# Pair 1 of a 32-sequence pipeline by split operands, with a reordered opening, weight splitting schedule and last block

## The chip, the cores and the metric

One core of one Trainium2 chip. The time is the device time of one execution in microseconds; the kernel before ran three times, 877.86, 878.02 and 879.75 us, median 878.02. A profiled execution is a fourth one. TensorE (PE) multiplies matrices, VectorE (DVE), ScalarE (ACT) and GpSimd (POOL) work on elements, SyncE (SP) issues nearly all DMAs. Each engine runs its instructions in its written order and waits on semaphores by hand.

## The reference

x is [32, 128, 512] in float32: 32 sequences of 128 tokens. Four residual stages follow one another:

1. Attention pooling. scores = v . tanh(x W1 + b1); per sequence a mask of one of three kinds (before, after, all but itself); softmax, pooling of x, division by the count of unmasked positions; added to x.
2. Adapter, one of 7 by sequence. z = relu(x Wd + bd); y = x + z Wu + bu; layer norm of y with gain and bias; added to x.
3. Reaction and diffusion: zX times the second difference along features, zY times the one along tokens, zR x (1 - x); added to x.
4. Mixture. h = gelu(x W1 + b1), 2048 wide; 384 output columns by a shared W2, 128 by one of 8 experts; added to x.

Everything is float32.

## The kernel before

**Pairs and steps.** Sequences are worked in 16 pairs (256 tokens); s or p is a pair, j its half, k = 2s + j the sequence. `opening()` does stages 1 to 3 of pair 0 ("front" work). Then `step(p, front)` does stage 4 of pair p over 16 blocks t of 128 hidden features and, spread over the same blocks, the front of pair p + 1. Step 0 and step 1 are written out, the steps 2 to 13 or 14 are a hardware loop, and the last has no front. `STEADY` says at which t a piece stands: pt (the softmax weights turned and copied) at 4 and 6 for j = 0 and 1, pool at 5 and 7, up at 7 and 9, norm at 8 and 10, q (reaction on ScalarE) at 9 and 11, react at 11 and 13, mix (the additions of the stencil into x3) at 12 and 14.

**Split operands.** A product in plain fp32 takes TensorE several passes. A split product rounds each operand to a form that takes one pass (hi) and keeps the rest (lo), and adds hi x hi, hi x lo and lo x hi. ScalarE casts hi, VectorE subtracts for lo. Stage 4 is always split: `mlp_in(p, t)` is 12 products of 256 columns (L1051), `mlp_out(p, t)` 4 with h_hi (L1072) and 2 with h_lo (L1077) of 512 columns. TensorE's order in a step is `mlp_in(t)`, `front_piece(t)`, `mlp_out(t - 1)`. ScalarE's `hidden` makes h_hi (L542) and the full gelu (L544), VectorE's `hidden` h_lo (L802). The poolings (`plain_pool`, L1137) and up projections (`plain_up`, L1142) of pairs 0 and 1 are plain fp32; from pair `SPLIT_FROM` = 2 on they are `split_product` (L1128, L1130, L1132), for which ScalarE makes `wide_hi` of x (`split_x`) and of the up matrix (`split_up`, L587), `side_hi` of the weights (`round_weights`) and of z (`bottleneck`), and VectorE the lo parts (`split_wide_lo` L774, `split_side_lo` L778).

**Weights.** w1 and w2 with the first pair's experts (w2e) are loaded in 8 groups of two blocks (`load_weights(g)`, semaphore w_in[g]): group 0 to 5 in SP's opening, 6 and 7 at t = 0 and 1 of step 0. They are split once, in the opening and in step 0: `HI_BLOCKS` = {t: block} says behind which t ScalarE casts two blocks of w1 and of w2e (`split_weights_hi`, L529 and L530), `W1_LO_BLOCKS` and `W2_LO_BLOCKS` where VectorE subtracts (L758 and L764). From t = 11 on the second pair's experts are split too (`FIRST_SPLITS`, L534 and L769).

**SP's order in the opening**, behind weights 3: up matrix, up bias and gain of sequence 2; expert bias (be); weights 4; b2; x of pair 1 (`load_x_after(1)`); weights 5. In step 0: weights 6 and 7; be of pair 1 at t = 4, once `residual(0)` is done; at t = 6 lnb of sequence 3 once `base(1, 0)` is done, then its up matrix, once `up_done` says that the one before in the same buffer was used, then the down matrix of sequence 4.

**x3.** It holds pair 0's stage 3 result until GpSimd's `residual(0)` (at t = 2; it waits for b2 and be) has added the output biases to it into res, four operations (L500, L501). Then VectorE's `base(s, j)` (L857: pooled x plus the norm bias) overwrites it. `add_up_bias` (L863) and `moments` follow the up projection; GpSimd's `root` (L485) gives the reciprocal deviation; `scale` (L879) and `normalise` (L887) make x2 in xt, GpSimd's `neighbours` (L489) adds its left and right neighbours. `react` (L897), `add_columns` (L904) and `add_rows` (L911, L914) make x3. TensorE's `turn_x3(s, j)` (L1120) turns it in t = 15, ScalarE and VectorE split the turned form, and the next step's `mlp_in(s, 0)` reads it.

## Time and profile before

| | |
|---|---|
| median of three runs | 878.02 us |
| profiled execution | 877.2 us |
| its span, first to last instruction | 875.1 us |
| TensorE's mean granted clock | 0.999 of full speed |
| busy: PE, PEld, DVE, ACT, POOL | 864.4, 779.7, 622.3, 463.7, 108.5 us |
| DMA | 126.72 MB, mean 145 GB/s |

PE is TensorE's matmuls, PEld its weight loads, which run beside them. Busy time of different engines overlaps, so the shares don't add up to the span. A timeline row begins with the start in us from the span's start and the duration; in square brackets stands the idle time of the engine just before it and what ended it. The durations of neighbouring instructions of one engine overlap a little, so the distance between two starts is what an instruction takes of its engine.

### The profile page before, as it was taken

How to read it: one execution, taken by the hardware profiler on the slowest of the kernel's cores; microseconds unless marked ns; L12 is line 12 of the kernel's file. 1: busy time of each engine (PE TensorE's matmuls, PEld its weight loads, DVE VectorE, ACT ScalarE, POOL GpSimd, SP SyncE). 2: the span in 40 equal slices, each digit the busy share in tenths (PEclk: the TensorE clock that was granted, in tenths of full speed). 3: DMA queues.
4: the chain of work that ended last, by engine and by line, in shares of the span. 5: the costliest groups of instructions: out<-in, count | busy, mean ns of one | idle time of the engine just before them, and what ended most of it. 6: DMA issues, size and time to landing. Idle time of an engine off the chain costs nothing.

```text
span 875.1 us, 18926 instructions
## 1 busy us (share of the span) xinstructions
PE 864.4 (99%) x5520; PEld 779.7 (89%) x5520; DVE 622.3 (71%) x1300; ACT 463.7 (53%) x990; POOL 108.5 (12%) x143
## 2 busy tenths in 40 slices
PE   8999999999999999999999999999999999999998
PEld 6779999899999999999999998999999999998997
DVE  6889577676876868678685776758768686776721
ACT  2775645555555554645556455555555546455432
POOL 1030111101111100111001111011111001110100
PEclk9999999999999999999999999999999999999999
DMA  8995453544436355363544635444363563633300
GB/s 279 327 286 174 117 173 108 170 140 125 146 115 196 102 140 165 110 187 107 147 137 128 173 108 168 137 126 145 117 195 103 140 162 114 187 105 106 102 2 24
DMA packets 150547, 126.72 MB, mean 145 GB/s; under 512 B 17334, under 2 KB 118326, under 8 KB 150522
## 3 DMA queue, kind: packets, MB, share of 16 engines
q1 hardware_dynamic: 149690, 126.10, 48.3%
q10 hardware_dynamic: 832, 0.33, 0.1%
q8 instruction: 11, 0.18, 0.1%
q14 instruction: 14, 0.11, 0.1%
HBM read 102.26 MB, written 8.39 MB: 126 GB/s over the span
## 4 chain that ended last, share of the span: by engine, by line
PE 94%; SPq 3%; DMA 1%; issue 1%; ACT 0%; DVE 0%; DVEq 0%
PE h_ps L1051 41%; PE acc L1072 27%; PE acc L1077 13%; PE turn L1103 3%; PE sc L1206 2%; SPq L313 1%; DMA w2e_raw<-in_we 1%; PE sc L1114 1%; PE wide L1128 1%; PE turn L1128 1%; PE turn L1120 1%; PE wide L1120 1%; PE wide L1132 1%; PE wide L1130 1%; PE turn L1130 1%
## 5 line engine op out<-in xcount | busy, mean ns | idle before, releaser
L542 ACT ACTIVATE h_hi<-h_ps,cols 128x256 fp32r<-128x256 f32 x196 | 93.3, 476 | 292.9 <-PE h_ps L1051 292.8
L802 DVE TENSOR_TENSOR h_lo<-h_ps,h_hi 128x256 fp32r<-128x256 f32 x256 | 107.9, 421 | 175.8 <-ACT h_ps L544 173.7
L1072 PE MATMUL acc<-w2e_hi,h_hi 128*128 128x512 f32 x512 | 212.5, 415 | 0.0
L1072 PE MATMUL acc<-w2e_lo,h_hi 128*128 128x512 f32 x512 | 201.9, 394 | 0.0
L1051 PEld LDWEIGHTS h_ps<-x3T_hi,w_hi 128*128 128x128 f32 x1024 | 155.6, 189 | 19.8
L1051 PE MATMUL h_ps<-x3T_hi,w_lo 128*128 128x256 f32 x1024 | 164.6, 283 | 0.0
L1051 PE MATMUL h_ps<-x3T_lo,w_hi 128*128 128x256 f32 x1024 | 164.5, 283 | 0.0
L1051 PE MATMUL h_ps<-x3T_hi,w_hi 128*128 128x256 f32 x1024 | 163.1, 282 | 0.0
L1077 PE MATMUL acc<-w2e_hi,h_lo 128*128 128x512 f32 x512 | 158.8, 391 | 0.0
L544 ACT ACTIVATE h_ps<-h_ps,cols 128x256 f32<-128x256 f32 x256 | 114.7, 448 | 55.5 <-PE h_ps L1051 49.0
L1051 PEld LDWEIGHTS h_ps<-x3T_lo,w_hi 128*128 128x128 f32 x1024 | 141.1, 192 | 0.0
L1051 PEld LDWEIGHTS h_ps<-x3T_hi,w_lo 128*128 128x128 f32 x1024 | 140.9, 191 | 0.1
L1077 PEld LDWEIGHTS acc<-w2e_hi,h_lo 128*128 128x128 f32 x512 | 96.0, 188 | 22.3 <-DVE h_lo L802 0.4
L769 DVE TENSOR_TENSOR w2e_lo<-w2e_raw,w2e_hi 128x512 fp32r<-128x512 f32 x120 | 106.0, 884 | 6.3 <-ACT w2e_hi L534 6.2
L1072 PEld LDWEIGHTS acc<-w2e_lo,h_hi 128*128 128x128 f32 x512 | 97.0, 190 | 14.0 <-issue 0.7
L1072 PEld LDWEIGHTS acc<-w2e_hi,h_hi 128*128 128x128 f32 x512 | 96.9, 189 | 13.3 <-issue 0.7
L534 ACT CAST w2e_hi<-w2e_raw 128x512 fp32r<-128x512 f32 x120 | 74.4, 620 | 0.0
L500 POOL TENSOR_TENSOR res<-x,b_sb 128x384 f32<-128x384 f32 x32 | 33.6, 1049 | 321.9 <-DMA out_x<-res 303.3
L485 POOL TENSOR_TENSOR rstd<-vpe,half 128x1 f32<-128x1 f32 x32 | 19.6, 613 | 318.9 <-DVE vpe L874 318.9
L774 DVE TENSOR_TENSOR scratch<-xt,scratch 128x512 fp32r<-128x512 f32 x28 | 28.3, 1010 | 20.4 <-ACT scratch L566 20.4
L489 POOL TENSOR_TENSOR ya<-xt 128x510 f32<-128x510 f32 x31 | 32.1, 1036 | 82.3 <-DVE xt L887 82.3
L800 DVE CAST h_hi<-h_ps 128x256 fp32r<-128x256 f32 x60 | 25.1, 418 | 9.8 <-ACT h_ps L544 9.7
(174 smaller groups left out, 1002.2 us busy)
## 6 DMA issues: line engine op xcount, KB each, us to landing
w2e_raw<-in_we SPq DMA_DIRECT2D x256, 128.0 KB, 2.3
scratch<-xt SPq DMA_DIRECT2D x60, 224.0 KB, 3.4
xt<-in_x SPq DMA_DIRECT2D x16, 512.0 KB, 3.5
out_x<-res SPq DMA_DIRECT2D x32, 256.0 KB, 2.1
lnb_sb<-in_lnb SPq DMA_DIRECT2D x31, 256.0 KB, 4.3
uw_sb<-in_uw SPq DMA_DIRECT2D x31, 256.0 KB, 4.8
ub_sb<-in_ub SPq DMA_DIRECT2D x31, 256.0 KB, 3.7
lng_sb<-in_lng SPq DMA_DIRECT2D x31, 256.0 KB, 4.4
```

The source lines that it names most:

```text
L489: pool.tensor_tensor(ya[:, j, 1:D - 1], xt[:, j, 0:D - 2], xt[:, j, 2:D], ALU.add).then_inc(nb_made, 1)
L500: pool.tensor_tensor(res[:, j, 0:SH], x3[:, j, 0:SH], b2_sb[:, :], ALU.add).then_inc(res_made, 1)
L534: act.copy(experts_of(w2e_hi, c), experts_of(w2e_raw, c)).then_inc(e_hi_made, 1)
L542: act.activation(h_hi[:, t % 2, :], h_slot(t), ACT.Gelu, bias=b1_sb[:, t:t + 1]).then_inc(hi_by_act, 1)
L544: act.activation(h_slot(t), h_slot(t), ACT.Gelu, bias=b1_sb[:, t:t + 1]).then_inc(gelu_made, 1)
L769: dve.tensor_tensor(experts_of(w2e_lo, c), experts_of(w2e_raw, c), experts_of(w2e_hi, c).bitcast(F32), ALU.subtract).then_inc(e_lo_made, 1)
L774: dve.tensor_tensor(wide_lo[j], source, wide_hi[j].bitcast(F32), ALU.subtract).then_inc(wide_lo_made[j], 1)
L802: dve.tensor_tensor(h_lo[:, t % 2, :], h_slot(t), h_hi[:, t % 2, :].bitcast(F32), ALU.subtract).then_inc(h_lo_made, 1)
L1051: last = pe.matmul(h_slot(t), w[:, c, t * P:(t + 1) * P], v[:, c, :], start=(c == 0 and i == 0), stop=(c == DC - 1 and i == 2))
L1072: pe.matmul(acc[j][:, :], h_hi[:, t % 2, j * P:(j + 1) * P], w[:, t, cols], start=(t == 0 and i == 0), stop=False)
L1077: last = pe.matmul(acc[j][:, :], h_lo[:, t % 2, j * P:(j + 1) * P], w2e_hi[:, t, cols], start=False, stop=(t == HC - 1))
L1103: last = pe.matmul(dst, xT_of(s)[:, c, j * P:(j + 1) * P], adapter(2 * s + j)[0][:, c, :], start=(c == 0), stop=(c == DC - 1))
```

## The change

- `SPLIT_FROM` becomes 1: pair 1 is pooled and projected up by split products. Its x is split behind t = 3 and t = 4 (`FIRST_SPLIT_X`). `load_rest`'s wait ahead of the up matrix of sequence 3 thereby becomes the one for the lo split of the matrix before.
- The blocks 8 to 15 of the weights are split at other t.
- SP: the index load behind the first half of xT; weights 0 ahead of the second down matrix of pair 1; x of pair 1 ahead of weights 4, the expert bias behind them.
- ScalarE's opening: both halves of l0_w1 ahead of pt; `reaction(0, 1)` ahead of the exponentials of pair 1; w1 and w2 casts apart.
- VectorE's opening: `setup_stencil` behind `scores(0)`, pair 0's `soft` half by half, `react(0, 0)` ahead of `normalise(0, 1)`, `scores(1)` behind it; TensorE adds pair 0's penalties to the scores by a product with the identity, as it did for pair 1.
- TensorE: one warming product less; in the last block of the last pair the three kinds of product are done for one half and then for the other.

```diff
@@ -31,7 +31,9 @@
 RES_AT = 2
-SPLIT_FROM = 2
+SPLIT_FROM = 1
+
+FIRST_SPLIT_X = (3, 4)
@@ -41,9 +43,9 @@
-HI_BLOCKS = {0: 2, 1: 4, 2: 6, 3: 8, 5: 10, 6: 12, 7: 14}
-W1_LO_BLOCKS = {0: 2, 1: 4, 2: 6, 3: 8, 5: 10, 6: 12, 10: 14}
-W2_LO_BLOCKS = {0: 2, 2: 4, 3: 6, 4: 8, 6: 10, 9: 12, 11: 14}
+HI_BLOCKS = {0: 2, 1: 4, 2: 6, 5: 8, 7: 10, 8: 12, 9: 14}
+W1_LO_BLOCKS = {0: 2, 1: 4, 2: 6, 5: 8, 7: 10, 9: 12, 11: 14}
+W2_LO_BLOCKS = {0: 2, 2: 4, 3: 6, 5: 8, 8: 10, 10: 12, 13: 14}
@@ -354,8 +356,9 @@
             def opening():
-                sp.dma_start(idx[:, :, :], ids).then_inc(idx_in, 16)
                 for h in range(2):
+                    if h == 1:
+                        sp.dma_start(idx[:, :, :], ids).then_inc(idx_in, 16)
                     half_c, half_rows = slice(h * DC // 2, (h + 1) * DC // 2), slice(h * D // 2, (h + 1) * D // 2)
@@ -376,12 +379,13 @@
                 load_gain(e[1], 1, 1)
-                for j in range(2):
-                    e.append(index(0, 2 + j))
-                    sp.wait_ge(u_done, j + 1)
-                    load_down(e[2 + j], j, 2 + j)
+                e += [index(0, 2 + j) for j in range(2)]
+                sp.wait_ge(u_done, 1)
+                load_down(e[2], 0, 2)
                 es = [index(1, j) for j in range(2)]
                 load_weights(0, es)
+                sp.wait_ge(u_done, 2)
+                load_down(e[3], 1, 3)
                 for j in range(2):
@@ -396,11 +400,11 @@
                 load_gain(e[2], 0, 2)
+                load_x_after(1)
+                load_weights(4, es)
                 load_expert_bias(es, 0)
-                load_weights(4, es)
                 sp.wait_ge(lap_done, 2)
                 sp.dma_start(b2_sb[:, :], b2.rearrange("a n -> (a n)").partition_broadcast(P)).then_inc(b2_in, 16)
-                load_x_after(1)
                 load_weights(5, es)
@@ -522,11 +526,14 @@
         def _(act):
-            def split_weights_hi(w, n):
+            def split_w1_hi(w, n):
...
                 act.copy(w1_hi[:, :, part], w1_raw[:, :, part]).then_inc(w1_hi_made, 1)
+
+            def split_w2_hi(w, n):
+                act.wait_ge(w_in[w // 2], 64)
                 act.copy(w2e_hi[:, w:w + n, :], w2e_raw[:, w:w + n, :]).then_inc(w2_hi_made, 1)
@@ -551,11 +558,12 @@
             def exponentials(s):
+                ahead = isinstance(s, int) and s < 2
                 act.wait_ge(nmax_made, s + 1)
...
                 for j in range(2):
-                    source = sc[:, 1, j * P:(j + 1) * P] if isinstance(s, int) and s == 1 else prob[:, j, :]
+                    source = sc[:, 1, j * P:(j + 1) * P] if ahead else prob[:, j, :]
                     act.activation(prob[:, j, :], source, ACT.Exp, bias=nmax[:, j:j + 1],
@@ -619,10 +627,9 @@
                 for h in range(2):
-                    if h == 1:
-                        act.dma_start(pt_i, pt.rearrange("a n -> (a n)").partition_broadcast(P)).then_inc(pt_in, 16)
                     half_c, half_rows = slice(h * DC // 2, (h + 1) * DC // 2), slice(h * D // 2, (h + 1) * D // 2)
                     act.dma_start(l0_w1_raw[:, half_c, :], l0_w1[half_rows, :].rearrange("(c p) n -> p c n", p=P)).then_inc(hid_in[h], 16)
+                act.dma_start(pt_i, pt.rearrange("a n -> (a n)").partition_broadcast(P)).then_inc(pt_in, 16)
                 act.dma_start(zxyr[:, :, :].rearrange("p a n -> p (a n)"),
@@ -645,16 +652,18 @@
                 reaction(0, 0)
+                reaction(0, 1)
                 exponentials(1)
-                split_weights_hi(0, 1)
-                reaction(0, 1)
+                split_w1_hi(0, 1)
...
                 act.activation(unread[:, :], half[:, :], ACT.Gelu)
+                split_turned(0, 0)
                 copy_u(1, 0, u_next[0])
-                split_turned(0, 0)
                 split_turned(0, 1)
+                split_w2_hi(0, 1)
                 copy_u(1, 1, u_next[1])
-                split_weights_hi(1, 1)
+                split_w1_hi(1, 1)
+                split_w2_hi(1, 1)
@@ -669,23 +678,21 @@
                     for j in range(2 if front else 0):
-                        if t == STEADY["split_x"][j] and not first:
+                        if t == (FIRST_SPLIT_X if first else STEADY["split_x"])[j]:
                             split_x(s, j)
...
                             copy_weights(s, j, at_of[0])
-                            if not first:
-                                round_weights(s, j)
-                        if t == STEADY["pool"][j] and first:
-                            plain_bottleneck(s, j, zT_of[0])
-                        if t == STEADY["pool"][j] and not first:
+                            round_weights(s, j)
+                        if t == STEADY["pool"][j]:
                             bottleneck(s, j)
...
                     if first and t in HI_BLOCKS:
-                        split_weights_hi(HI_BLOCKS[t], 2)
+                        split_w1_hi(HI_BLOCKS[t], 2)
+                        split_w2_hi(HI_BLOCKS[t], 2)
                     if first and t in FIRST_SPLITS:
@@ -802,7 +809,7 @@
-            def penalties(s):
+            def penalties(s, steps=(0, 1, 2)):
@@ -810,11 +817,13 @@
                     need(dve, pool_done, 2 * s)
-                for j in range(2):
+                for j in range(2 if 0 in steps else 0):
                     k = 2 * s + j
...
                 for m, mask in ((1, before), (2, ident)):
+                    if m not in steps:
+                        continue
                     for j in range(2):
@@ -824,25 +833,36 @@
                 dve.wait_ge(sc_done, s + 1)
-                if isinstance(s, int) and s == 1:
-                    dve.wait_ge(exp_made, 2)
+                if isinstance(s, int) and s < 2:
+                    need(dve, exp_made, 2 * s)
                     dve.tensor_reduce(nmax[:, :], sc[:, 1, :].rearrange("p (j n) -> p j n", j=2), AX.X, ALU.max,
...
                                   ALU.add).then_inc(ms_made, 1)
-                dve.wait_ge(ms_made, 1 if isinstance(s, int) and s == 0 else s)
+                dve.wait_ge(ms_made, s - 1)
                 need(dve, exp_made, 2 * s)
...
             def soft(s):
+                if isinstance(s, int) and s == 0:
+                    for j in range(2):
+                        one = slice(j, j + 1)
+                        dve.wait_ge(exp_made, j + 1)
+                        dve.tensor_tensor(den[:, one], esum[:, one], cnt[:, one], ALU.mult).then_inc(den_made, 1)
+                        dve.wait_ge(den_made, j + 1)
+                        dve.reciprocal(rden[:, one], den[:, one]).then_inc(rden_made, 1)
+                        dve.wait_ge(rden_made, j + 1)
+                        dve.scalar_tensor_tensor(prob[:, j, :], prob[:, j, :], rden[:, one], ident[:, :],
+                                                 ALU.mult, ALU.add).then_inc(soft_made, 1)
+                    return
                 dve.wait_ge(exp_made, 2 * s + 2)
                 dve.tensor_tensor(den[:, :], esum[:, :], cnt[:, bass.ds(2 * s, 2)], ALU.mult).then_inc(den_made, 1)
-                dve.wait_ge(den_made, s + 1)
+                dve.wait_ge(den_made, s + 2)
                 need(dve, soft_made, 2 * s)
                 dve.reciprocal(rden[:, :], den[:, :]).then_inc(rden_made, 1)
-                dve.wait_ge(rden_made, s + 1)
+                dve.wait_ge(rden_made, s + 2)
                 for j in range(2):
@@ -926,11 +946,12 @@
                 scores(0)
+                setup_stencil()
                 soft(0)
-                penalties(1)
-                for j in range(2):
-                    base(0, j)
-                setup_stencil()
+                penalties(1, (0, 1))
+                base(0, 0)
+                penalties(1, (2,))
+                base(0, 1)
                 add_up_bias(0, 0)
@@ -938,9 +959,9 @@
                 scale(0, 1)
+                react(0, 0)
+                normalise(0, 1)
                 scores(1)
-                normalise(0, 1)
-                react(0, 0)
                 dve.wait_ge(react_made, 1)
@@ -982,16 +1003,16 @@
                         k = 2 * s + j
-                        if t == STEADY["split_x"][j] and not first:
+                        if t == (FIRST_SPLIT_X if first else STEADY["split_x"])[j]:
                             split_wide_lo(xt[:, j, :], j, 2 * (s - SPLIT_FROM) + 1)
-                        if t == STEADY["pt"][j] and not first:
+                        if t == STEADY["pt"][j]:
                             split_side_lo(small[:, :], j, 2 * (s - SPLIT_FROM) + 1)
...
                             base(s, j)
-                        if t == STEADY["pool"][j] and not first:
+                        if t == STEADY["pool"][j]:
                             split_side_lo(zT_of[0], j, 2 * (s - SPLIT_FROM) + 2)
@@ -1065,6 +1086,18 @@
                     need(pe, sum_made, 4 * p)
+                if isinstance(p, int) and p == NPAIR - 1 and t == HC - 1:
+                    for j in range(2):
+                        cols = slice(j * P, j * P + D)
+                        for i, (v, w) in enumerate(((h_hi, w2e_hi), (h_hi, w2e_lo), (h_lo, w2e_hi))):
+                            if i == 2:
+                                pe.wait_ge(h_lo_made, n + 1)
+                            last = pe.matmul(acc[j][:, :], v[:, t % 2, j * P:(j + 1) * P], w[:, t, cols],
+                                             start=False, stop=(i == 2))
+                        if j == 0:
+                            last.then_inc(acc0_done, 1)
+                    last.then_inc(out_done, 1)
+                    return
@@ -1076,21 +1109,23 @@
                                      start=False, stop=(t == HC - 1))
-                    if j == 0 and isinstance(p, int) and p == NPAIR - 1 and t == HC - 1:
-                        last.then_inc(acc0_done, 1)
                 last.then_inc(out_done, 1)
...
-                second = isinstance(s, int) and s == 1
+                ahead = isinstance(s, int) and s < 2
                 pe.wait_ge(th_made, s + 1)
+                if ahead:
+                    pe.wait_ge(pen_made, 6 * s + 6)
+                    pe.wait_ge(masks_made, MASK_OPS)
+                    need(pe, nmax_made, s)
+                    need(pe, exp_made, 2 * s)
+                    pe.matmul(sc[:, 1, :], ident[:, :],
+                              w1_raw[:, 1, (HC - 2) * P:HC * P] if s == 1 else prob[:, :, :].rearrange("p j n -> p (j n)"),
+                              start=True, stop=False)
                 if isinstance(s, int) and s == 0:
                     pe.wait_ge(tab, VREP_OPS)
-                if second:
-                    pe.wait_ge(ms_made, 1)
-                    pe.wait_ge(pen_made, 12)
-                    pe.matmul(sc[:, 1, :], ident[:, :], w1_raw[:, 1, (HC - 2) * P:HC * P], start=True, stop=False)
-                pe.matmul(sc[:, 1, :], vrep[:, :], th[:, :], start=not second, stop=True).then_inc(sc_done, 1)
+                pe.matmul(sc[:, 1, :], vrep[:, :], th[:, :], start=not ahead, stop=True).then_inc(sc_done, 1)
@@ -1149,7 +1184,7 @@
                 pe.wait_ge(warm_set, 1)
-                keep_busy(warm, 10)
+                keep_busy(warm, 9)
                 for c in range(DC):
@@ -1226,16 +1261,10 @@
                         pe.wait_ge(x3T_lo_made, 2 * s)
-                        if isinstance(p, int) and p == 0:
-                            plain_pool(s, j)
-                        else:
-                            split_product(j, 2 * (s - SPLIT_FROM) + 1, True, pool_done)
+                        split_product(j, 2 * (s - SPLIT_FROM) + 1, True, pool_done)
                     if t == STEADY["up"][j]:
                         pe.wait_ge(base_made, k + 1)
-                        if isinstance(p, int) and p == 0:
-                            plain_up(s, j)
-                        else:
-                            split_product(j, 2 * (s - SPLIT_FROM) + 2, False, up_done)
+                        split_product(j, 2 * (s - SPLIT_FROM) + 2, False, up_done)
...
                 s = p + 1
```

## Rows read from the trace of the kernel before

**Rows 1.** The page's first part: busy us, share of the span, instructions.
```profile
PE 864.4 (99%) x5520; PEld 779.7 (89%) x5520; DVE 622.3 (71%) x1300; ACT 463.7 (53%) x990; POOL 108.5 (12%) x143
```
**Rows 2.** Windows: width; busy PE, PEld, DVE, ACT, POOL; clock; DMA share, GB/s.
```profile
40.00:50.00 10.00, 8.51 (x53) 7.11 (x52) 8.53 (x8) 7.79 (x13) 6.29 (x4) 1.00 1.03 338
50.00:60.00 10.00, 10.00 (x59) 8.26 (x59) 8.29 (x15) 7.83 (x13) 0.57 (x2) 1.00 0.93 271
```
**Rows 3.** Timeline of TensorE, step 0: start, us, instruction, idle before.
```profile
46.29 0.49 PE L1114 MATMUL sc<-prob,th 128*128 128x128 f32 x2 [1.49 <-ACT prob L577]
...
80.43 0.60 PE L1120 MATMUL wide<-ident,x 128*128 128x128 f32 x4
```
**Rows 4.** Chain of waits: start, us of the span taken, what.
```profile
46.78 0.86 PE wide L1137 x2
...
107.27 0.23 PE wide L1128
```
**Rows 5.** Timeline of VectorE, opening.
```profile
16.17 0.17 DVE L750 TENSOR_SCALAR nzr<-zxyr 128x32 f32<-128x32 f32 x1
...
24.10 1.55 DVE L897 TENSOR_TENSOR x<-x,xt 128x512 f32<-128x512 f32 x1
...
27.79 0.75 DVE L955 SCALAR_TENSOR_TENSOR x<-acc,zxyr,x 128x512 f32<-128x512 f32 x1
```
**Rows 6.** Timeline of VectorE, step 0.
```profile
52.65 1.22 DVE L758 TENSOR_TENSOR w_lo<-w_raw,w_hi 128x1024 fp32r<-128x1024 f32 x1 [0.34 <-ACT w_hi L529]
53.80 1.48 DVE L764 TENSOR_TENSOR w2e_lo<-w2e_raw,w2e_hi 128x1280 fp32r<-128x1280 f32 x1
...
59.17 0.42 DVE L802 TENSOR_TENSOR h_lo<-h_ps,h_hi 128x256 fp32r<-128x256 f32 x1 [1.02 <-ACT h_ps L544]
...
61.99 0.43 DVE L802 TENSOR_TENSOR h_lo<-h_ps,h_hi 128x256 fp32r<-128x256 f32 x1 [0.75 <-ACT h_ps L544]
62.82 0.69 DVE L863 TENSOR_TENSOR ya<-turn,ub_sb 128x512 f32<-128x512 f32 x1 [0.40 <-DMA ub_sb<-in_ub]
...
68.02 2.08 DVE L758 TENSOR_TENSOR w_lo<-w_raw,w_hi 128x1024 fp32r<-128x1024 f32 x1
...
79.56 0.75 DVE L914 SCALAR_TENSOR_TENSOR x<-scratch,zxyr,x 128x512 f32<-128x512 f32 x1
```
**Rows 7.** Timeline of GpSimd, step 0; last, L501 by its tile (min/median/max ns).
```profile
43.71 1.02 POOL L500 TENSOR_TENSOR res<-x,b_sb 128x384 f32<-128x384 f32 x1 [18.61 <-DMA b_sb<-in_b]
...
48.31 1.72 POOL L501 TENSOR_TENSOR res<-x,be_sb 128x128 f32<-128x128 f32 x1
...
67.98 1.04 POOL L489 TENSOR_TENSOR ya<-xt 128x510 f32<-128x510 f32 x1 [1.46 <-DVE xt L887]
...
L501 POOL TENSOR_TENSOR res<-x,be_sb x32: 454/462/1715, 44.7 to 832.3; 128x128 f32<-128x128 f32 x32
```
**Rows 8.** SP's timeline; then DMA issues of three short windows: KB, us to landing.
```profile
51.24 0.33 SPq L289 DMA_DIRECT2D lnb_sb<-in_lnb  x1
54.41 0.33 SPq L279 DMA_DIRECT2D uw_sb<-in_uw  x1
...
w2e_raw<-in_we SPq DMA_DIRECT2D x1, 128.0 KB, 6.2
...
lnb_sb<-in_lnb SPq DMA_DIRECT2D x1, 256.0 KB, 5.1
...
uw_sb<-in_uw SPq DMA_DIRECT2D x1, 256.0 KB, 2.7
```
**Rows 9.** Timeline of ScalarE, step 0, `hidden(0, 8)`.
```profile
58.19 0.47 ACT L542 ACTIVATE h_hi<-h_ps,cols 128x256 fp32r<-128x256 f32 x1 [0.62 <-PE h_ps L1051]
```
**Rows 10.** Groups by line of VectorE from 130 to 800: busy us, mean ns, idle.
```profile
L774 DVE TENSOR_TENSOR scratch<-uw_sb,scratch 128x512 fp32r<-128x512 f32 x25 | 17.1, 682 | 0.0
```
**Rows 11.** Chain of waits, the end.
```profile
870.93 0.24 PE acc L1077
...
871.20 0.56 DVE res L791
```

## The prediction

> **What bounds the kernel now.** The page's first part comes first: TensorE is busy 864 of 875.1 us [rows 1]. So a microsecond on another engine counts only where TensorE waits for it. Next the windows and TensorE's timeline. Behind the opening, which takes about 30 us, it has one hole, in the window 40 to 50 [rows 2]: 1.49 us before L1114 [rows 3]. L1114 is in `mix_projected` for the second pair; it waited for a ScalarE copy, which stood behind the hi split of blocks 8 and 9, which waited for their weights. Call the sixteen blocks of pair 0 with pair 1's front between them "the first step". It ends for the next pair with `turn_x3(1, 1)`, at 80.43 with no wait before it [rows 3]. VectorE's timeline of the same stretch is the one to read closely: the last writer of x3, L914, began at 79.56 and took 0.75, so it ended at 80.31, 0.12 before TensorE turned the tile [rows 6, 3]. There the first step is bound by TensorE and VectorE at once. What the change puts on VectorE ahead of 80.31 is paid; what it takes from TensorE is not paid back unless VectorE also comes earlier. After the first step code and load don't change until the tail, and TensorE is busy there throughout. So the time is decided by when x3 of the second pair is made, and by the tail.
>
> **TensorE's own terms.** A plain fp32 product of 512 columns costs 0.86 us (two records), a split one 0.23 each, three times 0.70 [rows 4]. Two poolings and two up projections: 4 x 0.16 = 0.64 us less. The hole: block 8 now is split at t = 5, not 3, so the copy of t = 4 stands behind nothing that waits for a DMA: 1.49 us less.
>
> **The opening.** Four tiny operations (L750 to L753, from 16.17, 0.2 us each) move from ahead of `add_up_bias(0, 0)` into the wait for the exponentials [rows 5]: 0.6 us earlier on VectorE's way to that bias, less some 0.1 that the serial per-half `soft(0)` costs. `react(0, 0)`, 1.55 us beside GpSimd's `neighbours`, where VectorE's subtraction of that size takes 0.68 [rows 5, 10], goes ahead of it, into VectorE's wait for the root, and `reaction(0, 1)` on ScalarE goes ahead of the exponentials. x3 of pair 0 was done at 27.79 + 0.75 = 28.5 [rows 5]; I take 1.2 us earlier (bounds: -0.2, if the new order on ScalarE is late for `split_turned(0, 0)`, to 1.5). The addition of the penalties on TensorE (256 fp32 columns, half of 0.86) replaces one VectorE addition of the same length: nothing. The index load goes behind the first half of xT; no row shows SP waiting for it; 0 to 0.4 us, taken as nothing since that queue is behind its own backlog later. If TensorE alone counted, `turn_x3(1, 1)` came at 80.43 - 1.2 - 1.49 - 0.64 = 77.1.
>
> **VectorE in the first step.** It gets four lo subtractions of 128x512 at 0.68 [rows 10] and four of 128x128 at under 0.3, about 3.2 us counted by spacing (0.6 and 0.2). The larger matter is the order. I follow it by the rows.
>
> (a) At t = 5, `base(1, 0)` overwrites x3, which GpSimd's `residual(0)` reads; it waits for all four of those operations. They began at 43.71, when b2 had landed, and the last ended at 48.31 + 1.72 = 50.03 [rows 7]; VectorE was then occupied with the lo splits of block 8. Now x of pair 1 (512 KB) is loaded before weights 4 and b2: at the 338 GB/s of [rows 2] b2 lands 1.5 us later, 45.1. VectorE, with block 8 after `base`, gets there at about 44.9 and stands. Undisturbed, GpSimd's four take 2 x (1.02 + 0.46) = 3.0 (the first of them, and L501's median over the kernel, [rows 7]), so `base(1, 0)` starts at 48.1, 2 us earlier than before, but with 3.2 us idle and block 8's two splits (2.55 us: 1.15 from 52.65 to 53.80 and 1.40 for L764 by spacing [rows 6]) still to do.
>
> (b) `base(1, 1)` at t = 7 would be ready at 48.1 + 6.8 = 54.9 (block 8, side and wide splits, two h_lo, bias and moments). It needs lnb of sequence 3, and SP issues that behind the last weights at about 50.6 instead of 51.24. The last of weights 7, issued at 49.1, landed after 6.2 us at 55.3, and lnb 5.1 us after its issue, 56.3 [rows 8]. I take 55.8. The up matrix follows at once, because its wait is now for the lo split of the one before it and not for `up_done`: issued at 51.1 instead of 54.41. Bounds of its landing: 2.7 us as then, with an empty queue, and 6.2 as the weights: 53.8 to 57.3. I take 56.5, 0.7 us of transfer behind lnb, near the full-queue row since the queue is full.
>
> (c) ScalarE at t = 7 first does `split_up(1, 1)`, now new there, which waits for that matrix, and only then blocks 10 and 11 (0.94 and 1.17, the spacing of the same pairs in the trace) and `hidden(0, 8)`, which began at 58.19 without ScalarE being late [rows 9]. Now: 56.6 + 0.5 + 0.94 + 1.17 = 59.2, and `h_lo(8)` 1.0 us behind it at 60.2, against 59.17 before [rows 6]: +1.05.
>
> (d) From `h_lo(8)` to the last L914's end took 80.31 - 59.17 = 21.14 us, of which 0.75 and 0.40 were waits [rows 6]. Ahead of 59.17 blocks 10 to 13 were nearly all done. Now, behind it, come five splits (w2 of 10, w1 and w2 of 12, w1 and w2 of 14), where there were three: +1.40 + 1.15. One more of them stands directly behind a `normalise`, where it meets `neighbours`: L758 took 2.08 instead of 1.22 at 68.02, while L489 ran from 67.98 [rows 6, 7]: +0.86. Waits gone: -1.15. Sum: 21.14 + 2.55 + 0.86 - 1.15 = 23.4, so x3 is made at 60.2 + 23.4 = 83.6: 3.3 us later than before. TensorE then waits in the h_lo products of blocks 9 and 11 and at `turn_x3(1, 1)`; opening, hole and products, 3.3 us in all, are hidden behind that.
>
> On that 0.86 a page bears. The trace: L758 with two SBUF inputs was long beside L489, L802 at 61.99, one input in PSUM, was 0.43 as ever [rows 6]. The Trainium skill, "SBUF — State Buffer", section "Who interferes with whom", has a VectorE instruction with two SBUF inputs and a GpSimd one that reads SBUF exclude one another, whichever is later waiting fully. By that rule, the trace agrees, and it speaks against this change: the split behind `normalise(1, 0)` now is of the kind that waits. Without it the sum would be 0.86 less.
>
> **The tail.** The last block finishes acc0 with its three products before acc1 starts. Before, acc0's third product was the fifth of six and ended at 871.17; VectorE's additions began at 871.20 [rows 11]. Now it is the third: 2 x 0.23 = 0.46 earlier. acc1 is done at 871.4 as before, when the two additions of acc0 (0.56 and 0.2) end at 871.5, so nothing of it is lost: 0.45 us less (bounds 0.35 and 0.46).
>
> **Sum.** +1.05 + 2.25 - 0.45 = +2.85 us. The profiled execution took 877.2 (span 875.1 and 2.1 around it): 880.05. The median of the runs is 0.8 above that execution, so in their terms 880.9; I say 880.6, as some of the waits in (b) may be shorter.
>
> **Rivals.**
> - *The loads come in time.* If lnb and the up matrix land by 54.9, VectorE runs without a wait from 48.1: `h_lo(8)` at 57.4, x3 at 80.9, +0.6, with the tail +0.15: 878.2. For it: an empty queue gave 2.7 us [rows 8]. Against: the weights ahead of them landed at 55.3.
> - *Faster: TensorE stays the bound.* VectorE was idle 1.47 + 1.71 = 3.2 us from 40 to 60 alone [rows 2]. If `residual(0)` is done when VectorE comes to `base(1, 0)`, and block 8 and the small splits fill these idle stretches, x3 can be made at about 78, and the step ends 2.4 us earlier, with the tail -2.85: 875.2; at TensorE's own limit (77.1) -3.8: 874.2. It decides at (a): b2 landed and added by 45.5 or so. Against: b2 is loaded later than before.
> - *More of the same.* The matrix lands at 57.3, VectorE's subtractions in SBUF meet GpSimd's residual or roots once more: another 0.8 + 0.9 on 880.6: 882.3.
> - *The split does not do what it says*: if the hole at L1114 stays, because w_in of block 8 still holds ScalarE ahead of `bottleneck(1, 0)`, nothing changes in the sum, as it is VectorE that ends the step; I give it no time of its own.
>
> **How the numbers follow.** Forecast 0.44, loads in time 0.24, faster 0.2, more 0.12. A measurement of this kernel tells about 0.2%, 1.8 us, from no change. Slower than 879.8: most of the forecast (its own range 879.3 to 881.8), all of "more", some of "loads in time": 0.58. Faster than 876.2: 0.2. Same: 0.22. The range reaches from the faster case to "more": 875.2 to 882.4.
>
> **What would show it.** Right: VectorE idle about 3 us at L857 behind GpSimd's L501 near 45 to 48; ScalarE's L587 or VectorE's L857 of sequence 3 waiting for a DMA near 56; TensorE waits at L1077 and before L1120 at 80 to 84; L764 near 2.2 us behind the first L887. Wrong: no wait at L857, or x3 of the second pair made before 80. The hole at L1114 must be gone, four products of 0.23 in place of 0.86, and the opening 1.2 us shorter: these I hold surer than the total.

## The result and the profile after

The changed kernel takes 881.86 us (median, 880.96 to 882.25) against 877.86 (877.26 to 879.75) for the kernel before: ratio 1.0043, 95% interval 1.0034 to 1.0052, some 4 us slower. The profiled execution is at the upper end of its kernel's times, 882.2 us with a span of 880.1; that of before was at the lower end of its own, 877.2 with 875.1. So the two traces differ by 5.0 us and the medians by 4.0; the reading below explains the 5.0, and the experiments are weighed by their medians.

The page of the kernel after, its total and first part, for [rows 1]:

```profile
span 880.1 us, 18973 instructions
PE 865.9 (98%) x5524; PEld 780.1 (89%) x5524; DVE 623.9 (71%) x1309; ACT 466.0 (53%) x998; POOL 105.1 (12%) x143
```

TensorE's busy time is 1.5 us up although four plain products are gone; ends of matmuls are modelled, so this says little. The windows over the first step say more (width; busy PE, PEld, DVE, ACT, POOL; clock; DMA share, GB/s), for [rows 2]:

```profile
40.00:50.00 10.00, 10.00 (x66) 9.05 (x65) 7.58 (x13) 8.79 (x20) 3.07 (x4) 1.00 0.95 296
50.00:60.00 10.00, 9.22 (x57) 7.72 (x55) 6.24 (x13) 2.67 (x7) 0.55 (x1) 1.00 1.02 311
60.00:80.00 20.00, 16.46 (x95) 13.39 (x95) 18.57 (x28) 14.32 (x24) 3.53 (x3) 1.00 0.62 189
80.00:90.00 10.00, 8.82 (x54) 7.37 (x53) 9.93 (x19) 4.20 (x9) 0.00 (x0) 1.00 0.37 113
```

The hole in 40 to 50 is gone and the granted clock is full (1.00) in all four stretches; TensorE now idles 3.5 us from 60 to 80, where VectorE is busy 18.57 of 20 us. Just before, from 50 to 60, VectorE has 3.76 us free, 3.19 of them the wait for the norm bias shown below, and afterwards it has too much to do. TensorE's timeline (start, us, instruction, idle before and what ended it), for [rows 3]:

```profile
44.52 0.38 PE L1149 MATMUL sc<-prob,th 128*128 128x128 f32 x2
...
62.12 0.47 PE L1105 MATMUL acc<-w2e_hi,h_hi 128*128 128x512 f32 x1 [1.11 <-ACT h_hi L549]
67.22 0.73 PE L1110 MATMUL acc<-w2e_hi,h_lo 128*128 128x512 f32 x2 [0.94 <-DVE h_lo L809]
74.74 0.73 PE L1110 MATMUL acc<-w2e_hi,h_lo 128*128 128x512 f32 x2 [1.16 <-DVE h_lo L809]
...
85.75 0.66 PE L1155 MATMUL wide<-ident,x 128*128 128x128 f32 x4 [1.18 <-DVE x L934]
```

L1149 is the L1114 of before, without its 1.49 us of waiting. The last row is the turn of the second pair's x3, 5.3 us later than before (85.75 against 80.43), and TensorE waited for it. VectorE's timeline holds the whole way there, for [rows 5] down to 27.27 and for [rows 6] behind it:

```profile
17.74 0.69 DVE L883 TENSOR_TENSOR ya<-wide,ub_sb 128x512 f32<-128x512 f32 x1 [1.73 <-DMA ub_sb<-in_ub]
...
23.36 0.69 DVE L917 TENSOR_TENSOR x<-x,xt 128x512 f32<-128x512 f32 x1
...
27.27 0.75 DVE L976 SCALAR_TENSOR_TENSOR x<-acc,zxyr,x 128x512 f32<-128x512 f32 x1
...
48.35 0.69 DVE L877 TENSOR_TENSOR x<-wide,lnb_sb 128x512 f32<-128x512 f32 x1 [2.23 <-POOL res L505]
...
58.25 0.69 DVE L877 TENSOR_TENSOR x<-turn,lnb_sb 128x512 f32<-128x512 f32 x1 [3.19 <-DMA lnb_sb<-in_lnb]
59.53 0.69 DVE L781 TENSOR_TENSOR scratch<-uw_sb,scratch 128x512 fp32r<-128x512 f32 x1 [0.39 <-ACT scratch L595]
...
62.49 0.43 DVE L809 TENSOR_TENSOR h_lo<-h_ps,h_hi 128x256 fp32r<-128x256 f32 x1 [0.79 <-ACT h_ps L551]
...
64.47 2.35 DVE L771 TENSOR_TENSOR w2e_lo<-w2e_raw,w2e_hi 128x1280 fp32r<-128x1280 f32 x1
...
72.00 2.35 DVE L771 TENSOR_TENSOR w2e_lo<-w2e_raw,w2e_hi 128x1280 fp32r<-128x1280 f32 x1
...
84.95 0.75 DVE L934 SCALAR_TENSOR_TENSOR x<-scratch,zxyr,x 128x512 f32<-128x512 f32 x1
```

The reader is to see two waits and two long instructions. At 48.35 it is GpSimd's residual, at 58.25 the norm bias of sequence 3, which lands 2.4 us later than forecast. The two w2 splits of 2.35 us took 1.48 wherever GpSimd was quiet. ScalarE stands 5 us, for the up matrix (the row for [rows 9], with what held it):

```profile
58.88 0.62 ACT L595 CAST scratch<-uw_sb 128x512 fp32r<-128x512 f32 x1 [5.06 <-DMA uw_sb<-in_uw]
...
61.51 0.46 ACT L549 ACTIVATE h_hi<-h_ps,cols 128x256 fp32r<-128x256 f32 x1
```

Why the two loads are late is in SP's timeline of the kernel after, for [rows 8]:

```profile
1.24 0.37 SPq L361 DMA_DIRECT2D idx<-in_ids  x1
...
2.11 0.46 SPq L364 DMA_DIRECT2D cols<-in_cols  x1
5.21 0.40 SPq L275 DMA_DIRECT2D dw_sb<-in_dw  x1
...
41.56 1.41 SPq L315 DMA_DIRECT2D w2e_raw<-in_we  x2
46.34 0.38 SPq L304 DMA_DIRECT2D w_raw<-in_w  x1
...
49.00 1.70 SPq L305 DMA_DIRECT2D w2e_raw<-in_w  x1
50.89 0.95 SPq L315 DMA_DIRECT2D w2e_raw<-in_we  x2
52.02 0.87 SPq L299 DMA_DIRECT2D be_sb<-in_be  x2
53.08 0.33 SPq L291 DMA_DIRECT2D lnb_sb<-in_lnb  x1
53.59 0.33 SPq L281 DMA_DIRECT2D uw_sb<-in_uw  x1
```

There are three things to see. SP reads its first index, for `dw_sb`, once the index load has landed: that issue comes at 5.21; it was at 3.63 in the trace of before, where the load went first. Between 42.97 and 46.34 it issues nothing for 3.4 us; in its program the step's six index reads stand there, and a wait for `u_done`. The chain of waits has the reads alone (L250, six pairs of 0.27 and 0.15 us with small gaps), and e10 below says the same. And one weight issue took 1.70 us, where the same kind of issue at 46.77 took 0.51. From weights 6 to the up matrix SP issues with hardly a gap: these loads come as late as SP's own program comes to them. The chain of waits of this execution says the same: it holds the landing of `idx` (from 1.24, 2.97 us), then SP's reads and issues alone, down to the landing of the up matrix (from 53.59, 5.26 us).

The chain of waits at the end, for [rows 11]:

```profile
875.45 0.71 PE acc L1095 x3
...
876.18 1.25 DVE res L798 x3
```

### The profile page after: what moved, and what is told of

Its sections match the earlier page's. It is cut to its first block, busy times and chain, and to the rows that moved or that the text cites. A ratio compares the mean times of both kernels' runs of the same rounds, so it can differ in the third digit from the quotient of the medians.

```text
span 880.1 us, 18973 instructions
## 1 busy us (share of the span) xinstructions
PE 865.9 (98%) x5524; PEld 780.1 (89%) x5524; DVE 623.9 (71%) x1309; ACT 466.0 (53%) x998; POOL 105.1 (12%) x143
## 4 chain that ended last, share of the span: by engine, by line
PE 90%; SPq 5%; DVE 2%; issue 2%; DMA 1%; ACT 0%; POOL 0%; DVEq 0%
PE h_ps L1072 39%; PE acc L1105 25%; PE acc L1110 12%; PE turn L1138 3%; PE sc L1241 2%; SPq L315 1%; SPq L305 1%; PE wide L1155 1%; PE wide L1163 1%; PE turn L1163 1%; PE wide L1167 1%; PE wide L1165 1%; PE turn L1165 1%; PE turn L1167 1%; PE sc L1149 1%
## 5 line engine op out<-in xcount | busy, mean ns | idle before, releaser
L493 POOL TENSOR_TENSOR ya<-xt 128x510 f32<-128x510 f32 x31 | 32.1, 1036 | 87.8 <-DVE xt L907 87.8
```

What stands on the lines that cost most here:

```text
L493: pool.tensor_tensor(ya[:, j, 1:D - 1], xt[:, j, 0:D - 2], xt[:, j, 2:D], ALU.add).then_inc(nb_made, 1)
```

## The experiments

Each was timed in rounds with the kernel before, whose median was 877.77 with e1 to e4, 877.78 with e5 to e8 and 877.65 with e9 to e12. Ratios are to it, with 95% intervals; the kernel after stands at 1.0043 [1.0034, 1.0052]. A ratio can differ from that of two medians, as the times of the kernel before have a long upper tail: of its 35 executions with e1 to e4 the 8 with a mean granted clock of 0.997 or less took 878.95 us or more, and the 11 with 0.999 or more took 878.20 or less. e4 and e9 show one way in which that comes about.

**The index load alone (e1).** After, with the index load ahead of both halves of xT again:

```diff
+                sp.dma_start(idx[:, :, :], ids).then_inc(idx_in, 16)
                 for h in range(2):
-                    if h == 1:
-                        sp.dma_start(idx[:, :, :], ids).then_inc(idx_in, 16)
```

> The changed kernel with the index load first in SP's queue again, and nothing else undone. My theory: in the changed kernel SP stood 1.6 us at its first index read (down matrix of sequence 0 issued at 5.21 instead of 3.63), which made the bias of sequence 0 late for VectorE in the opening (1.73 us idle at L883) and carried on to the norm bias and the up matrix of sequence 3, issued at 53.08 and 53.59; ScalarE waited 5.06 us for that matrix and held the gelu of block 8. With the index first these two are issued 1 to 2 us earlier, ScalarE's wait falls to under 4 us, x3 of the second pair is made at about 84 instead of 85.7, and the time is 1.3 to 2.0 us below the changed kernel's 881.9: 880.2. Rival (VectorE's added work alone ends the step, the loads only fill its idle time): no difference over 0.3 us, 881.7.

Measured 880.09 us, 1.0025 [1.0014, 1.0036]: 1.6 us less than after by the ratios, as expected, though the intervals just overlap. Its trace, VectorE:

```profile
55.10 0.69 DVE L876 TENSOR_TENSOR x<-turn,lnb_sb 128x512 f32<-128x512 f32 x1 [1.63 <-DMA lnb_sb<-in_lnb]
...
59.43 0.42 DVE L808 TENSOR_TENSOR h_lo<-h_ps,h_hi 128x256 fp32r<-128x256 f32 x1 [0.79 <-ACT h_ps L550]
```

The norm bias is there at 55.10, not 58.25: its issue came 2.5 us earlier (50.55). SP was 1.5 us earlier at weights 6 (44.87 against 46.34), and the rest is the weight issue that took 1.70 in after and 0.51 here. The 1.5 can't be put down to the index load by this pair of traces alone: e5 has the index load first too and came to weights 6 at 46.32, while e2 and e12, with the load late, came there at 45.61 and 45.85. What the load costs rests on the medians of e1 and after, and the way by which it costs it is not shown. `h_lo(8)` at 59.43 is where the trace of before had it [rows 6].

**The split alone (e2).** After, with the second pair plain as before (everything else kept):

```diff
-SPLIT_FROM = 1
+SPLIT_FROM = 2
-                        if t == STEADY["pool"][j]:
-                            bottleneck(s, j)
+                        if t == STEADY["pool"][j] and first:
+                            plain_bottleneck(s, j, zT_of[0])
+                        if t == STEADY["pool"][j] and not first:
+                            bottleneck(s, j)
...
+                        if isinstance(p, int) and p == 0:
+                            plain_pool(s, j)
```

> The changed kernel with pair 1 pooled and projected by plain fp32 as before, all its other edits kept (load order, block schedule, opening, tail). My theory (late loads plus block work moved behind them): VectorE still waits for the norm bias of sequence 3 to about 58, but ScalarE no longer waits for the up matrix ahead of blocks 10 and 11 and of the gelu of block 8, and about 0.8 us of small lo parts behind that point are gone: x3 of the second pair at 83 to 83.5, time 2.2 to 2.7 us below the changed kernel, 879.4, still slower than before. Rival (the eight lo and eight hi parts are the whole cost): with them gone the opening and the tail are all that is left, 876 to 877, faster than before.

Measured 878.72, 1.0011 [1.0001, 1.0020], somewhat better than the theory's 879.4; the rival's 876 to 877 is ruled out. The split costs 2.8 us here (0.0032 of ratio, intervals apart) although it takes 0.64 us from TensorE. The trace (VectorE) says where:

```profile
59.25 0.42 DVE L812 TENSOR_TENSOR h_lo<-h_ps,h_hi 128x256 fp32r<-128x256 f32 x1
```

`h_lo(8)` begins 3.2 us earlier than in after, and from there to x3 both take 23.2 us, so the whole price is paid ahead of it. The norm bias is used 0.7 us earlier (57.51 against 58.25). Of the other 2.5 us some 0.8 are the subtractions, on the engine that ends the step, and 1.44 are the three waits of after (0.39, 0.26, 0.79) behind ScalarE, which stood for the up matrix. `SPLIT_FROM` also sets what SP waits for ahead of that matrix, so e2 is not the arithmetic alone; SP issued it at 52.97 in e2 and at 53.59 in after.

**Blocks 10 ahead of that wait (e3).** `HI_BLOCKS` with 6: 10 in place of 7: 10, so that ScalarE splits them before it stands.

> The changed kernel with ScalarE's hi casts of blocks 10 and 11 at t = 6 instead of 7, so ahead of the cast that waits for the up matrix. My theory: the gelu of block 8 then comes 2.1 us earlier, and VectorE, which needs 1.75 us from the matrix's cast through its lo part and block 10, is at h_lo of block 8 about 1.2 us earlier (61.3 instead of 62.5); time 1.2 us less, 880.7. Rival (ScalarE's place in the chain doesn't matter because VectorE's own backlog is longer): 881.7.

Measured 880.89, 1.0029 [1.0019, 1.0039]: 1.2 us better by the ratios, as expected, with intervals that overlap. In its trace `h_lo(8)` begins at 61.63, where 61.3 was expected and after has 62.49. So by the trace, what ScalarE has ready before it stands is taken out of the wait's price.

**The tail alone (e4).** Before, with only the last block's product order of after:

```diff
+                if isinstance(p, int) and p == NPAIR - 1 and t == HC - 1:
+                    for j in range(2):
+                        for i, (v, w) in enumerate(((h_hi, w2e_hi), (h_hi, w2e_lo), (h_lo, w2e_hi))):
...
+                        if j == 0:
+                            last.then_inc(acc0_done, 1)
```

> The kernel before with the one edit in the last block, one half's three kinds of product and then the other's. My theory: 0.45 us less, 877.4 where the kernel before has 877.9; the profile shows VectorE's first addition 0.46 us earlier against the last product. Rival (the last store's landing sets the end whatever comes first): no change in the distance from the last product to the end of the span.

Measured 877.51, 0.9994 [0.9984, 1.0005]: not told from no change, nor from -0.45. The traces tell it: from the turn of the second pair's x3 to the end is 875.1 - 80.43 = 794.67 us in before; with the new tail it is 794.35 in after, 794.41 in e1 and 794.48 in e4, which is 0.2 to 0.35 less. From the first product of the last block alone it is 5.23 us to the end in before, 4.82 in after and e4 and 4.91 in e1. So the tail gives 0.2 to 0.4. The same trace holds something else. TensorE, before's code but for the tail, with a window of two us between (columns as above):

```profile
47.25 0.75 PE L1124 MATMUL sc<-prob,th 128*128 128x128 f32 x2 [2.69 <-ACT prob L577]
...
48.00:50.00 2.00, 2.00 (x5) 0.87 (x4) 2.00 (x3) 1.37 (x4) 2.00 (x2) 0.50 1.05 357
...
83.02 0.60 PE L1130 MATMUL wide<-ident,x 128*128 128x128 f32 x4
```

Nothing in the first step differs from before, yet its hole is 2.69 us and not 1.49, and the turn comes 2.6 us later. The hole began 0.2 us earlier and is 1.2 longer, because the weights of block 8 kept ScalarE waiting 2.56 us where it was 1.36. The other 1.6 us is the clock. Behind the hole TensorE was granted half of it, 1.2 GHz (0.83 from 46 to 48, 0.50 from 48 to 50, 0.81 from 50 to 52), where before, behind 1.49 us of standing, kept 1.00. From L1124 to the turn TensorE takes 35.8 us here and 34.1 in before, without a wait in either. So the first step hangs on when loads land, and a late one can cost twice, once as a hole and once as clock. Both differ from one execution to the next by more than most edits here are worth. One profile can't weigh them.

**Weights 7 later (e5), and b2 earlier (e6).** e5 is e1 with `LATE_LOAD = {0: 6, 6: 7}`, so that lnb and the up matrix go ahead of weights 7. e6 adds the expert biases and b2 ahead of x and weights 4, so that `residual(0)` starts early.

> As e1 (index load first), and SP loads weights 7 at t = 6, behind the norm bias and the up matrix of sequence 3, instead of t = 1, ahead of them. My theory: what holds VectorE's base(1, 1) (1.63 us in e1) and ScalarE's split_up(1, 1) (3.58 us in e1) is weights 7 in the DMA queue ahead of those two loads. Both waits go, h_lo of block 8 starts at about 57 instead of 59.4, and the time is about 2.3 us below e1's 880.1: 877.8. Rival (VectorE's backlog from the wait for residual(0) and the moved blocks is what counts; the two waits only stand in for it): 0.5 to 1 us below e1, 879.3.

> As e5, and the expert bias and b2 are loaded ahead of x of pair 1 and of weights 4, so that GpSimd's residual(0) can start earlier. My theory: VectorE's wait at base(1, 0) (2.2 us in the changed kernel and in e1) goes wholly, and since VectorE's work is what ends the first step, the time falls by 1.5 to 2.2 us against e5: 876. Rival (the wait at base(1, 0) is cover for something that comes later anyway, as weights 4 or the gelu of block 7): within 0.5 us of e5.

Measured: e5 878.08, 1.0007 [0.9997, 1.0017], near the expected 877.8 (by the ratios 1.6 us below e1, with intervals that overlap). e6 878.77, 1.0006 [0.9996, 1.0016], not the gain of nearly 2 us: its rival held. In e6 GpSimd's residual started at 40.10 and VectorE no longer waited for it. But its trace (VectorE, and one row of ScalarE) shows the time spent elsewhere:

```profile
40.13 2.33 DVE L770 TENSOR_TENSOR w2e_lo<-w2e_raw,w2e_hi 128x1280 fp32r<-128x1280 f32 x1
...
52.48 0.47 ACT L548 ACTIVATE h_hi<-h_ps,cols 128x256 fp32r<-128x256 f32 x1 [1.58 <-PE h_ps L1071]
53.47 0.42 DVE L808 TENSOR_TENSOR h_lo<-h_ps,h_hi 128x256 fp32r<-128x256 f32 x1 [1.72 <-ACT h_ps L550]
```

The early residual now runs beside two w2 splits, which took 2.33 and, at 43.32, 2.30 instead of 1.48. TensorE waits 0.49 us for an h_lo and 0.51 for a side_lo of VectorE's there and falls behind. At 53.47 VectorE then stands for a gelu, and that gelu stands for TensorE's products. The late x of pair 1 is not it: ScalarE waited 0.31 us for it. The wait that (a) forecast is real, but by these runs its removal brought no gain that can be told: part of it came back as longer subtractions, and VectorE, earlier, stood for TensorE.

**The w2 splits off the normalise (e7, e12) and the plain twin (e8).** e7 is e6, and e12 is after itself, with

```diff
-W2_LO_BLOCKS = {0: 2, 2: 4, 3: 6, 5: 8, 8: 10, 10: 12, 13: 14}
+W2_LO_BLOCKS = {0: 2, 2: 4, 3: 6, 5: 8, 7: 10, 9: 12, 11: 14}
```

> As e6, and the lo splits of w2 for blocks 10, 12 and 14 stand at t = 7, 9 and 11 instead of 8, 10 and 13, so that none follows a normalise, where GpSimd's neighbours runs; each took 2.35 us there instead of 1.48. My theory: 1.7 us of VectorE's time go; the time falls until TensorE is the bound, which by the hole (1.5), the products (0.64), the tail (0.45) and an opening some 1.8 us shorter lies 4.4 below the kernel before, 873.4: I expect 874.5. Rival (the exclusion costs what it costs wherever GpSimd's operation falls, since then another subtraction meets it): no change against e6.

> As e7, but pair 1 is pooled and projected in plain fp32 as before. It says what the split products themselves are worth once nothing is late. My theory: TensorE is then the bound, so the plain form is 0.64 us slower than e7: 875.1. Rival (VectorE still ends the step): the plain form is 1 to 3 us faster than e7, as 3.2 us of VectorE's work are gone.

> The changed kernel with only the w2 table moved off the normalise: lo splits of blocks 10, 12 and 14 at t = 7, 9 and 11. My theory (a subtraction of two SBUF operands behind normalise waits 0.87 us for GpSimd's neighbours, twice, and VectorE's 0.79 us idle before h_lo of block 8 is filled): 2.5 us below the changed kernel, 879.4. Rival (no exclusion, or it moves to the next subtraction): within 0.7 us of it, 881.3 or more.

Measured: e12 879.71, 1.0025 [1.0015, 1.0035], 1.6 us better than after by one table, between its theory (2.5) and its rival (at most 0.7); the intervals just overlap. Its VectorE, at the places of the two rows of 2.35:

```profile
60.18 1.49 DVE L771 TENSOR_TENSOR w2e_lo<-w2e_raw,w2e_hi 128x1280 fp32r<-128x1280 f32 x1
61.59 0.42 DVE L809 TENSOR_TENSOR h_lo<-h_ps,h_hi 128x256 fp32r<-128x256 f32 x1
...
67.30 1.49 DVE L771 TENSOR_TENSOR w2e_lo<-w2e_raw,w2e_hi 128x1280 fp32r<-128x1280 f32 x1
...
71.02 1.21 DVE L917 TENSOR_TENSOR x<-x,xt 128x512 f32<-128x512 f32 x1
...
73.29 1.48 DVE L771 TENSOR_TENSOR w2e_lo<-w2e_raw,w2e_hi 128x1280 fp32r<-128x1280 f32 x1
...
81.89 0.75 DVE L934 SCALAR_TENSOR_TENSOR x<-scratch,zxyr,x 128x512 f32<-128x512 f32 x1
```

The splits are 1.48 or 1.49 again. From `h_lo(8)` to the end of L934 it takes 82.64 - 61.59 = 21.05 us, against 85.70 - 62.49 = 23.2 in after. One split (1.40) now comes before `h_lo(8)`, and both meetings of a split with `neighbours` (0.87 each) are gone, 3.14 us in all. But 1 us comes back: the second `neighbours`, from 70.64 to 71.68, now meets `react`, which took 1.21 instead of 0.68, and VectorE stands 0.35 us for a gelu that the longer split used to cover. So the rival, a meeting that moves to the next subtraction, was right in part. On top of other repairs the table brings less: e7 877.99, 0.9997 [0.9987, 1.0007], 0.0009 better than e6 with overlapping intervals, and 3.5 us short of its forecast of 874.5. e8, e7 with the pair plain, took 879.2, 1.0013 [1.0003, 1.0024], slower than e7, where 875.1 was forecast, and not by the split: in its profile VectorE stood 4.46 us for the up bias of sequence 3, TensorE stood 3.47 us behind it, and the granted clock was 0.50 from 68 to 74. It tells nothing of the split's worth.

**The old block tables (e9).** After, with before's `HI_BLOCKS`, `W1_LO_BLOCKS` and `W2_LO_BLOCKS`.

> The changed kernel with the three tables of weight blocks as before the change. My theory (work moved behind block 8 is one of the two large terms): the hole ahead of the second pair's mixing comes back, some 2 us, but doesn't show in the time; the gelu of block 8 is held by the late up matrix as in the changed kernel, and behind it 2.55 us of splits and one 0.87 us exclusion are gone: 3.3 us below the changed kernel, 878.6. Rival (the hole is paid as well, as TensorE has no slack): 1.2 us below it, 880.7.

Measured 879.99, 1.0015 [1.0001, 1.0028], between theory and rival. The hole is back in its trace (TensorE), and longer than ever, and the clock falls behind it (a window, then two rows of the chain of waits):

```profile
47.23 0.49 PE L1149 MATMUL sc<-prob,th 128*128 128x128 f32 x2 [2.99 <-ACT prob L585]
...
52.00:54.00 2.00, 2.00 (x10) 1.90 (x10) 2.00 (x5) 0.79 (x1) 0.00 (x0) 0.50 1.09 363
...
52.37 2.51 PE h_ps L1072 x12
...
56.36 1.43 PE h_ps L1072 x12
...
84.30 0.60 PE L1155 MATMUL wide<-ident,x 128*128 128x128 f32 x4
```

Still this kernel is 2.5 us faster than after by the ratios, with intervals apart (1.9 by the medians). So moving the splits later cost more on VectorE's way behind 60 than it saved on TensorE's at 45. But the hole isn't free, as the theory had it. The same twelve products take 2.51 us at half clock and 1.43 at full. From 49.8 to the turn at 84.30 TensorE doesn't wait once, so in this execution TensorE ends the step, and the hole and the clock behind it are paid. The ten times fit that: 877.67 us with a mean granted clock of 1.000, 878.9 to 879.7 with 0.998, 879.9 to 880.75 with 0.995 or 0.996. The rival had this step right, if not its size.

**Weights 6 and 7 ahead of the index reads (e10, e11).** SP's 3.4 us of reading indices stand ahead of weights 6. e10 is e7's order and table, with weights 6 and 7 moved into the opening; e11 is the same with the pair plain.

```diff
                 load_weights(5, es)
+                sp.wait_ge(u_done, 4)
+                load_weights(6, es)
+                load_weights(7, es)
```

> As e7, but weights 6 and 7 are issued in SP's opening, ahead of its six index reads for the first step (3.4 us of SP's time), instead of at t = 0 and 6. My theory: nothing VectorE needs in the first step is late any more, so its work alone is left, 0.8 us below e7 (the wait for the up bias of sequence 3): 877.2. Rival (the full queue makes the norm bias late again): as e6, 878.8.

> As e10 with pair 1 in plain fp32. In e8 VectorE stood 4.46 us for the up bias of sequence 3, loaded behind weights 7, which hid what the plain form is worth. My theory: with the loads early the plain form frees 3.2 us of VectorE's work for 0.64 us of TensorE's, TensorE is the bound and the time 875.5, below both kernels. Rival (the bias is late here as well): 878 to 879.

Measured: e10 880.11, 1.0022 [1.0009, 1.0034]; e11 878.25, 1.0003 [0.9992, 1.0015]. Both theories missed (877.2 and 875.5); e11 came out as its rival said, e10 above its own. The trace of e10 (SP) shows why the loads are late again:

```profile
38.33 3.09 SPq L305 DMA_DIRECT2D w2e_raw<-in_w  x1
...
48.55 1.28 SPq L315 DMA_DIRECT2D w2e_raw<-in_we  x2
53.34 0.88 SPq L299 DMA_DIRECT2D be_sb<-in_be  x2
54.40 0.33 SPq L291 DMA_DIRECT2D lnb_sb<-in_lnb  x1
```

Single issues took up to 3.09 us where many loads stood in a row, and the gap of 3.5 us, 49.83 to 53.34, now stands directly ahead of lnb. The wait for `u_done` stands ahead of weights 6 there, so the gap is the index reads (the residual that be waits for had ended at 45.83). Moving the weights ahead of the reads only moved the reads behind them. The pair of kernels does give the split's price once more: 1.9 us (0.0019, intervals just overlapping).

Of the twelve, e7 and e4 have ratios just under 1 and none is told from the kernel before; no version that beats both was found.

## Why the prediction came out as it did

Direction and mechanism held: VectorE ends the first step, TensorE's savings are hidden behind it in the trace of after, and 880.6 was forecast where 881.86 came (range up to 882.4). One term of the sum was well off, the +1.05 at `h_lo(8)`, which measured +3.3; two terms outside the sum, the opening and the index load, were off too. By its own steps:

- **TensorE's terms and the hole**: right for this pair of traces. The products come 0.23 us apart (51.18, 51.41, 51.65), there is no wait at L1149 [rows 3, 4], and as forecast nothing of it shows in the time. The prediction took the hole as its 1.49 us and no more. In e4 and e9 it was 2.69 and 2.99, and the clock behind it fell to half, which no term has; e9 is 1.9 to 2.5 us faster than after although it pays for both.
- **The opening, -1.2**: off, inside its bounds. L976 ended at 28.02 against 28.54, 0.5 us earlier. `react` takes 0.69 and no longer 1.55, as forecast [rows 5], but the up bias wasn't there: 1.73 us of waiting at L883. In e1 that wait was 0.29, and x3 of pair 0 was done at 26.45. In e5, with the index load first as in e1, it was 1.91, so it isn't the index load's alone.
- **The index load, "taken as nothing"**: wrong. That no row shows SP waiting for it doesn't mean that nothing waits: in before SP issued nothing from 2.60 to 3.63 either, with the load first. The 0 to 0.4 us became 1.6 at SP's first index read (5.21 against 3.63). e1's medians put it at 1.6 us of the whole, with intervals that just overlap. That the backlog on SP doesn't swallow it is not shown: SP came to weights 6 at 46.34 in after, and at 45.24 in before but 46.24 in e4.
- **(a) `base(1, 0)` behind `residual(0)`**: right in place and time, forecast at 48.1 and run at 48.35. The wait was 2.23 us, not 3.2, as VectorE came there later. e6 shows no gain from taking it away.
- **(b) lnb at 55.8, the up matrix at 56.5, bounds to 57.3**: wrong, outside its own bounds: their users ran at 58.25 and 58.88. From issue to use took 5.2 and 5.3 us, near the row that was used [rows 8]; the issue time was off, 53.08 in place of 50.6. Between e1's trace (50.55) and this one lie 1.5 us at weights 6 and 1.0 by the long weight issue. How much of it is chance can be seen with after's own order of loads: e3 and e9 issued lnb at 53.13 and 53.02, e12 at 51.97.
- **(c) +1.05 at `h_lo(8)`**: so +3.3 (62.49 against 59.17), by the same 2.3 us that (b) was off. The steps from the landing to `h_lo(8)` held: 58.88 to 62.49 is 3.6, as forecast from 56.6 to 60.2.
- **(d) 23.4 us from `h_lo(8)` to x3**: right, 23.2. The two splits behind a `normalise`, one more than before as counted, took 2.35 each beside `neighbours` (L493, 1.04 at 64.44) [rows 6, 7].
  The Trainium skill, "SBUF — State Buffer", section "Who interferes with whom", has the later of the two wait fully; here it lost 2.35 - 1.48 = 0.87 us. By that rule, e12 agrees: moved off the meeting, the splits take 1.48 or 1.49, and `react`, which has taken their place beside `neighbours`, takes 1.21 and not 0.68.
- **The tail, -0.45**: overestimated a little, 0.2 to 0.4 by the traces.

Sum of the trace: +5.4 at x3 and -0.3 in the tail, +5.0 where +2.85 stood. In medians it is +4.0 against +2.7. Of the 2.2 us of excess in the traces 1.0 is the long weight issue, which before's execution didn't have in this stretch. The rival "loads in time" needed them by 54.9; e1 and e5 show what it would have been worth, with lnb used at 55.10 in e1 and without a wait in e5: 880.1 and 878.1. The latter is the rival's 878.2 in the median, but not by its times: e5's profiled execution took 879.0, with the turn at 82.59, where the rival has x3 at 80.9. The faster rival would have needed the residual early: e6 had that, and was not faster, as the residual met two splits.

What stays open: the shares. Index load 1.6, split 2.8, block tables 2.5, of them the w2 table 1.6, all taken from 4.0 us: they don't add up. The likely reason is that each alone shortens the same chain, where the next wait then decides. Which wait follows in e6 and e10 was read in one execution each, so it isn't shown for the median. What the old tables would be worth without the low clock was not measured either.

## What to carry over

A queue's issuing engine is a resource of its own: before a load is moved, find the first register read that needs it, and follow every later issue on that engine. A hole on TensorE can cost more than its length: behind 2.69 and 2.99 us of standing the granted clock was half for some microseconds, behind 1.49 it was not. When an engine other than TensorE ends a stage, count a cheaper matmul form by what it adds there, not by what it takes from TensorE. And run the same code twice before a difference between two traces is explained: here one stage moved by 2.6 us with nothing changed in it.

## What the runs showed that was not expected

- SP issued nothing from 2.57 to 5.21 at its first index read, and went on 4.0 us after it had issued the index load behind one half of xT (2.9 us with the load first, 0.72 to 3.63 in before; 3.6 in e12 with after's order). Six reads in a row took it 3.4 us.
- A DMA issue can hold SP itself: a weight issue took 0.51 us behind a stretch without issues, 1.70 at 49.00 in after, 3.09 in e10. That the queue was full there is the likely reason, not a shown one.
- Where TensorE stood for 2.69, 2.99 and 3.47 us (e4, e9, e8) the granted clock was 0.50 (1.2 GHz) soon behind it, for some 3 to 7 us; the holes of 1.49 us and less in the first steps of before and after left it at 1.00 (2.4 GHz).
- With the index load first in both, the up bias of the opening was used at 16.2 us in e1 and 18.05 in e5: landing times differ by nearly 2 us between executions.
